# One transformer block on one core: x and the weights laid out turned by the host, a 128-row bias matmul, the output projection in pairs

## The chip, the cores and the metric

The kernel runs on one core of one Trainium2 chip. TensorE (PE, with its weight loads as PEld), VectorE (DVE), ScalarE (ACT), GpSimd (POOL) and the DMA queue of SyncE (SP) work from five instruction streams that wait for one another on semaphores. The metric is device time in microseconds (us), the median of several executions.

## The reference

A post-norm transformer block with linear attention on x of 8 x 1024 x 256 in float32, 16 heads of 16:

```
q, k = elu(x @ Wq.T + bq) + 1, elu(x @ Wk.T + bk) + 1;  v = x @ Wv.T + bv
KV = sum over s of k v (per batch and head);  Z = 1 / (q . sum(k) + 1e-6)
x1 = layernorm(x + (q KV Z) @ Wo.T + bo)
h = gelu(layernorm(x1)*g1 + c1 @ ternary(w1).T + b1)          # hidden 1024
out = layernorm(x1 + (layernorm(h)*g2 + c2) @ ternary(w2).T + b2)
ternary(w) = clip(round(w / s), -1, 1) * s,  s = mean |w|
```

## The kernel before

The 8192 rows are worked in 16 halves of 512 rows (half a sequence), four tiles of 128 rows each. Two halves share one key-value sum, which must be complete before either attends, so the queries, keys and values of half h + 2 are projected while half h goes through attention, the output projection, the first norm and the first feed-forward matmul, and half h - 1 through the second. Float32 matmuls are made of fp32r parts: each operand is split into a hi part (ACT rounds it) and a lo part (DVE subtracts the hi part), and hi*hi + lo*hi + hi*lo are added in PSUM.

All five streams are written out by hand, and each engine works in the order of its own list. `half(h)` is that list for one half in each engine's block; a loop runs halves 2 to 11, the others stand singly, and the last two are interleaved by hand. PSUM has three rings: T (three banks), M (two) and F (two), and a class `Uses` numbers the uses of each ring; a filler waits until the use that held the bank before is drained.

What the change touches, by lines of the profile:

- `turn` (L499): PE transposes of up to four 128x128 blocks into a T bank. Before, it turns the attention rows, z, gelu's output (for the second norm's statistics by DVE's bn_stats, L1064), and x (`turn_x`, eight for a half, between the third and the fourth `feed_1`). In the setup it also turns Wq, Wk, Wv, Wo (`turn_square`), w1, the vectors, and in half 0 w2.
- `hi_parts` (L838, ACT) and `lo_parts` (L1001, L1003, DVE) split what stands in a T bank. For x of half h + 3 they stand behind the gelu j = 3 and the g_lo j = 2 of half h.
- `project_q` (L516), `project_kv` (L528) and its last matmul (L530), which adds bk + 1 from two rows: `pe.matmul(M[bank][:, 0:E], ones_r[:], bk_parts[:], ...)` with 2 x 128 and 2 x 256 operands.
- `project_o` (L565): one 128-row tile in half an M bank, four a half; `make_y1` (L1084, L1087, DVE) adds x + bo of the tile to it and takes its statistics; then POOL's powers (L429, L430) and `make_z` (L1104).
- `feed_1` (L586), `make_gelu` (L867) and `make_g_hi` (L872) on ACT, `make_g_lo` (L1138) on DVE from two SBUF tensors, g and g_hi; `feed_2` (L604); `make_y2` (L1115).
- POOL, in one half: r1 (L429, L430), the second norm's r2 (L387), its mean rows into x1_e (L400, L404), `rows_plus_bo` of half h + 2 (x_bo = x_in + bo, L373, 128x1024), r3 of half h - 2 (L411, L413, L415), x1_e of half h (L439, and the addition of e_all, L444, 128x1024), and the output rows (L423).
- SP loads x of half h + 4 (512 KB) when x of h + 2 is turned and added to bo, and stores half h - 2.
- the setup: SP loads Wq, x, Wk, Wv, six vectors, w1, w2, x, Wo; PE turns them; DVE sums |w1| and |w2| (L1187), rounds and clips them (L1195, L1199), takes -1 as the floor on the way out of the T banks (L1231, L1237), and makes the bias rows `bk_parts` (L1174 to L1182, 2 x 256).

Of the kernel before, what the change touches and what calls it, by code (L numbers as in the profile page):

```python
# [27 lines left out]
F32R = mybir.dt.float32r  # L28
# [4 lines left out]
P = 128  # L33
# [31 lines left out]
def block_kernel(nc, x, Wq, bq, Wk, bk, Wv, bv, Wo, bo, ln1_g, ln1_b, w1, b1, ln2_g, ln2_b, w2, b2, out):  # L65
    B, S, E = x.shape
    HID = w1.shape[0]
# [42 lines left out]
    x_v = x.rearrange("b s e -> (b s) e").rearrange("(n p t) e -> p n t e", p=P, t=NT)  # L110
    out_v = out.rearrange("b s e -> (b s) e").rearrange("(n p t) e -> p n t e", p=P, t=NT)

    with ExitStack() as ctx:
# [15 lines left out]
        ones_r = sb("ones_r", [2, P], F32R)  # L129
# [25 lines left out]
        bk_parts = sb("bk_parts", [2, E], F32R)  # L155
# [17 lines left out]
        x_in = sb("x_in", [P, 2, NT, E])  # L173
# [118 lines left out]
        def _(sp):  # L292
            def load_x(h):
                sp.dma_start(x_in[:, h.par], x_v[:, h.at(1)]).then_inc(x_loaded[h.par], 16)

# [4 lines left out]
            load_x(Half(0))  # L300
            load_w(1, Wk)
            load_w(2, Wv)
            load_vectors(sp, (("b1", b1), ("g2", ln2_g), ("c2", ln2_b)))
# [189 lines left out]
        def _(pe):  # L493
# [146 lines left out]
            for t in range(NT):  # L640
                project_kv(t, mu)
# [818 lines left out]
```

## Time and profile before

| | |
|---|---|
| median of 3 executions | 693.12 us (692.5 to 695.46) |
| profiled execution, span from first to last instruction | 692.4 us (no other time is listed for it; the median lies 0.7 us above) |
| PE, DVE, ACT, POOL busy | 93%, 82%, 56%, 52% of the span |
| mean granted TensorE clock | 0.981 of full speed |
| DMA | 20.7 MB, 30 GB/s on average; 285 GB/s in the first 17 us |

A matmul's busy time overlaps the next one's, so the spacing of matmuls counts and not their sum. An idle time with a releaser behind it ("idle before <-DVE xt_lo") says which engine's result ended the wait; "issue" is time in which nothing that the profile shows was waited for.

### The profile page before, as it was taken

To read this page: it belongs to the slowest core of one execution; us is meant where nothing else is said; L and a number is where in the kernel's file an instruction comes from. 1 tells how busy PE (TensorE), PEld (TensorE's weight loads), DVE (VectorE), ACT (ScalarE), POOL (GpSimd) and SP (SyncE) were. 2 spreads that over 40 slices of the span, in tenths; PEclk is the share of its full clock that TensorE was granted. 3 is DMA by queue.
4 is the path that set the end of the run, shared out by engine and by line. 5 is a ranking of instruction groups with operands and counts; after the bars stand their busy time and mean duration, and the time that the engine had idled before them with its cause. 6 is when DMAs were issued, how large, how long until landed. Compare 5 with 4: busy or idle time off the path is not lost.

```text
span 692.4 us, 12674 instructions
## 1 busy us (share of the span) xinstructions
PE 647.3 (93%) x4055; PEld 549.6 (79%) x4055; DVE 564.5 (82%) x1390; ACT 389.2 (56%) x674; POOL 358.8 (52%) x460
## 2 busy tenths in 40 slices
PE   6998899999999999999999999999999999988795
PEld 4776678787887878788788878878887878977685
DVE  6676577889898789987898798987899787978887
ACT  4544557647574764658376574847566574704461
POOL 3104106249193755829374572928366391874763
PEclk9999999999999999999999999999999999999799
DMA  8100000001000010100000010000001000000002
GB/s 285 43 2 30 1 1 1 30 3 38 23 32 30 6 55 0 61 0 30 30 30 31 0 61 0 30 30 30 30 0 62 1 1 31 1 32 1 22 9 92
DMA packets 7678, 20.72 MB, mean 30 GB/s; under 512 B 704, under 2 KB 3168, under 8 KB 7648
## 3 DMA queue, kind: packets, MB, share of 16 engines
q1 hardware_dynamic: 7636, 20.33, 8.0%
q8 instruction: 17, 0.28, 0.2%
q14 instruction: 13, 0.11, 0.1%
q10 hardware_dynamic: 12, 0.00, 0.0%
HBM read 11.94 MB, written 8.39 MB: 29 GB/s over the span
## 4 chain that ended last, share of the span: by engine, by line
PE 64%; DVE 20%; issue 10%; ACT 3%; POOL 1%; DMA 1%; SPq 1%; DVEq 0%; ACTq 0%; POOLq 0%
PE M L528 14%; PE T L499 11%; PE M L604 10%; DVE g_lo L1138 9%; PE F L586 8%; PE M L565 7%; PE state L541 4%; DVE st L1064 4%; PE F L516 4%; PE M L530 3%; PE T L555 2%; ACT g_hi L872 2%; DVE xt_lo L1001 2%; DVE attn L1056 1%; DMA b_all<-in_L_ffn_b 1%
## 5 line engine op out<-in xcount | busy, mean ns | idle before, releaser
L1138 DVE SCALAR_TENSOR_TENSOR g_lo<-g,vec,g_hi 128x512 fp32r<-128x512 f32 x128 | 151.4, 1185 | 30.3 <-ACT g_hi L872 29.9
L867 ACT ACTIVATE g<-F,b_all,step 128x512 f32<-128x512 f32 x128 | 99.7, 779 | 87.0 <-PE F L586 86.6
L429 POOL TENSOR_TENSOR r<-var,minus_half 128x4 f32<-128x4 f32 x16 | 16.7, 1047 | 220.7 <-DVE var L1096 220.7
L604 PE MATMUL M<-w_t,g_hi 128*128 128x256 f32 x496 | 126.6, 291 | 2.9 <-DVE g_lo L1138 2.9
L604 PE MATMUL M<-w_t,g_lo 128*128 128x256 f32 x496 | 123.5, 286 | 0.0
L854 ACT ACTIVATE v_sb<-M 128x256 f32<-128x256 f32 x64 | 24.6, 385 | 152.4 <-PE M L530 152.4
L586 PE MATMUL F<-at_hi,w_t 128*128 128x512 f32 x256 | 109.1, 426 | 0.0
L586 PE MATMUL F<-at_lo,w_t 128*128 128x512 f32 x256 | 102.1, 399 | 0.0
L604 PEld LDWEIGHTS M<-w_t,g_hi 128*128 128x128 f32 x496 | 95.4, 192 | 4.6 <-DVE g_lo L1138 3.3
L604 PEld LDWEIGHTS M<-w_t,g_lo 128*128 128x128 f32 x496 | 95.1, 192 | 1.1
L1064 DVE BATCH_NORM_STATS2 st<-T 128x6 f32<-128x512 f32 x128 | 87.5, 687 | 10.1 <-PE T L499 10.1
L872 ACT ACTIVATE g_hi<-g,vec 128x512 fp32r<-128x512 f32 x128 | 89.6, 712 | 0.0
L499 PE MATMUL T<-ident,g 128*128 128x128 f32 x544 | 78.2, 277 | 8.4 <-DVE st L1064 3.8
L499 PEld LDWEIGHTS T<-ident,g 128*128 128x128 f32 x544 | 64.7, 143 | 24.7 <-issue 6.4
L528 PE MATMUL M<-wkv_hi,xt_hi 128*128 128x512 f32 x128 | 56.8, 444 | 2.1 <-DVE bk_parts L1182 2.1
L1018 DVE TENSOR_TENSOR k_sb<-exp_k,M 128x256 f32<-128x256 f32 x64 | 26.7, 417 | 38.2 <-ACT exp_k L860 38.2
L586 PEld LDWEIGHTS F<-at_hi,w_t 128*128 128x128 f32 x256 | 49.0, 191 | 7.4 <-ACT g L867 0.7
L586 PEld LDWEIGHTS F<-at_lo,w_t 128*128 128x128 f32 x256 | 49.1, 192 | 6.7
L555 PE MATMUL T<-kv,q_t 128*128 128x136 f32 x256 | 41.5, 297 | 13.5 <-DVE attn L1056 9.6
L555 PEld LDWEIGHTS T<-kv,q_t 128*128 128x128 f32 x256 | 34.8, 192 | 21.1 <-DVE attn L1056 12.2
L387 POOL TENSOR_TENSOR r<-var,minus_half 128x4 f32<-128x4 f32 x16 | 16.6, 1036 | 67.1 <-DVE minus_mean L1074 67.1
L404 POOL TENSOR_TENSOR x_e<-x_e,mean_rows 128x256 f32<-128x256 f32 x60 | 51.3, 866 | 0.0
(159 smaller groups left out, 1530.4 us busy)
## 6 DMA issues: line engine op xcount, KB each, us to landing
x_in<-in_L_attn_hidden_states SPq DMA_DIRECT2D x16, 512.0 KB, 3.3
out<-y SPq DMA_DIRECT2D x15, 512.0 KB, 2.6
g<-in_L_ffn_w SPq DMA_DIRECT2D x2, 1024.0 KB, 8.7
out<-y SPq DMA_DIRECT2D x2, 256.0 KB, 2.0
y<-in_L_attn_Wq SPq DMA_DIRECT2D x1, 256.0 KB, 2.7
z<-in_L_attn_Wk SPq DMA_DIRECT2D x1, 256.0 KB, 4.5
attn<-in_L_attn_Wv SPq DMA_DIRECT2D x1, 256.0 KB, 4.7
y<-in_L_attn_Wo SPq DMA_DIRECT2D x1, 256.0 KB, 10.5
```

The source lines that it names most:

```text
L404: pool.tensor_tensor(x1_e[:, h.par, t - 1], x1_e[:, h.par, t - 1], mean_rows[:, (t - 1) % 2], ALU.add).then_inc(x1_c_made, 1)
L499: mm = pe.transpose(T[bank][:, at * P:at * P + P], src, ident[:])
L516: mm = pe.matmul(F[bank][:], w[:, ec, c * P:c * P + P], xt[:, ec], start=(k == 0), stop=(k == 3 * EC - 1))
L528: pe.matmul(M[bank][:], xt[:, ec, t * P:t * P + P], w[:, ec], start=(k == 0), stop=False)
L555: mm = pe.matmul(T[bank][:, c * AW:c * AW + AW], q_t[:, h.par, c, t * P:t * P + P], kv[:, c], start=True, stop=True)
L565: mm = pe.matmul(M[bank][:, 0:E], a[:, ec, t * P:t * P + P], w[:, ec], start=(k == 0), stop=(k == 3 * EC - 1))
L586: mm = pe.matmul(F[bank][:], w1_t[:, ec, j * P:j * P + P], part[:, ec], start=(k == 0), stop=(k == 2 * EC - 1))
L604: mm = pe.matmul(rows[:, 0:E], part[:, h.par, j, t * P:t * P + P], w2_t[:, j], start=(j == 0 and part is g_hi), stop=(j == HC - 1 and part ...
L867: act.activation(g[:, j], F[bank][:], ACT.Gelu, scale=step[:, 0:1], bias=b1_all[:, j:j + 1]).then_inc(gelu_made, 1)
L872: act.activation(g_hi[:, h.par, j], g[:, j], ACT.Identity, scale=vcol("g2", j)).then_inc(g_hi_made, 1)
L1064: dve.bn_stats(st2[:, t, part], T[bank][:]).then_inc(t_drained, 1)
L1138: dve.scalar_tensor_tensor(g_lo[:, h.par, j], g[:, j], vcol("g2", j), f32(g_hi[:, h.par, j]), ALU.mult, ALU.subtract).then_inc(g_lo_made, 1)
```

## The change

Host: x is given a second time, turned (`x_turned`: for each half 128 x 2 x 512, the embedding in partitions), the weights are given turned, Wk and Wv joined in one array, and the six vectors as columns.

Steady halves: x no longer passes PE. SP loads the turned x of half h + 4 into `xt_raw` and the plain x of half h + 2 straight into `x_bo`, to which POOL adds bo in place. ACT takes x's hi part as one 128x1024 activation ahead of the Gelu table load; DVE takes the lo part as one 128x1024 subtraction where the two `lo_parts` stood. The key bias matmul has 128 rows, 126 of them zero. The output projection puts two tiles into one T bank; `make_y1` adds two tiles at once.

Setup: new order on every engine, below. x of half 1 is split into `at_hi`, `at_lo`, which are free then. w2's rounding moves into half 0, into the places where w2's transposes were clipped.

```diff
-    T_PRO, M_PRO, F_PRO = 17, 2 * NT, 2 * EC
+    OT = NT // 2
+    T_PRO, M_PRO, F_PRO = 2, 2 * NT, 2 * EC
-        T_AT.append(T_AT[n] + NT + 2 * EC + NT + EC * (n < NH - 3) + NT + 2 * (n == 0))
-        M_AT.append(M_AT[n] + (n >= 2) + NT * near + NT * (n < NH) + (NT - 1) * late)
+        T_AT.append(T_AT[n] + NT + EC + OT + NT * late + EC + 2 * (n == 0) + NT)
+        M_AT.append(M_AT[n] + (n >= 2) + NT * near + (NT - 1) * late)
+    def rows_used(h):
+        return T_AT[h.n] + 2 * T_PER * h.lap + NT + EC + (h.n >= 1) + OT
...
-        ones_r = sb("ones_r", [2, P], F32R)
+        ones_r = sb("ones_r", [P, P], F32R)
-        bk_parts = sb("bk_parts", [2, E], F32R)
+        bk_parts = sb("bk_parts", [P, E], F32R)
-        x_in = sb("x_in", [P, 2, NT, E])
+        xt_raw = sb("xt_raw", [P, 2, EC, TOK])
...
 # SP
+            def load_x(h):
+                sp.dma_start(x_bo[:, h.par], x_v[:, h.at(1)]).then_inc(x_loaded[h.par], 16)
+            def load_xt(h):
+                sp.dma_start(xt_raw[:, h.par], xt_v[:, h.at(1)]).then_inc(xt_loaded[h.par], 16)
+            sp.dma_start(wq_raw, wq).then_inc(w_loaded[0], 16)
+            load_xt(Half(0))
+            sp.dma_start(wkv_raw, wkv).then_inc(w_loaded[1], 16)
+            load_xt(Half(1))
+            sp.dma_start(w1_raw, w1.rearrange("p c h -> p (c h)")).then_inc(ffn_loaded[0], 16)
+            sp.dma_start(w2_raw, w2.rearrange("p j e -> p (j e)")).then_inc(ffn_loaded[1], 16)
             for dst, v in ((bv_all, bv), (bo_all, bo), (b2_all, b2)):
...
+            sp.dma_start(wo_raw, wo).then_inc(w_loaded[2], 16)
+            load_x(Half(0))
             load_x(Half(1))
+            for n in (2, 3):
+                sp.wait_ge(xt_made, n - 1)
+                load_xt(Half(n))
             def half(h):
                 if h.n + 4 < NH:
-                    sp.wait_ge(t_filled, T_AT[h.n] + 2 * T_PER * h.lap)
-                    sp.wait_ge(x_bo_made, h.at(1, 3))
-                    load_x(h.ahead(4))
+                    sp.wait_ge(xt_made, h.at(1, 3))
+                    load_xt(h.ahead(4))
+                if h.n < NH - 2:
+                    sp.wait_ge(t_drained, rows_used(h))
+                    load_x(h.ahead(2))
 # POOL: ones_r and bk_parts set first; rows_plus_bo in place
+                pool.tensor_tensor(x_bo[:, h.par], x_bo[:, h.par], bo_all[:, None, :].to_broadcast([P, NT, E]),
 # PE
+            def project_o(tu, at_hi=at_hi, at_lo=at_lo):
+                for i in range(OT):
+                    u, bank = tu.take()
+                    pe.wait_ge(t_drained, u - 2)
+                    for half_bank in range(2):
+                        t, k = 2 * i + half_bank, 0
...
+            pe.wait_ge(w_lo_made, 1)
+            pe.wait_ge(xt_made, 1)
             for c in range(EC):
                 project_q(Half(0), c, fu)
             pe.wait_ge(prep, PREP_BK)
+            pe.wait_ge(w_lo_made, 2)
             for t in range(NT):
                 project_kv(t, mu)
+            pe.wait_ge(xt_made, 2)
+            project_q(Half(1), 0, fu, at_hi, at_lo)
             pe.wait_ge(prep, PREP_ABS)
...
+            project_q(Half(1), 1, fu, at_hi, at_lo)
             sum_state(Half(0), NT)
+            for t in range(NT):
+                project_kv(t, mu, at_hi, at_lo)
             pe.wait_ge(prep, PREP_TERN1)
...
 # PE, half(h)
-                    pe.wait_ge(t_drained, tu.first - (NT if late else 0))
+                    pe.wait_ge(xt_made, h.at(1, 3))
-                    turn_w2(0, tu)
-                for t in range(NT):
-                    project_o(t, mu)
+                if h.n == 0:
+                    pe.wait_ge(w_lo_made, 3)
+                project_o(tu)
-                    if j == 2 and h.n < NH - 3:
-                        turn_x(h.ahead(3), tu)
 # ACT
+            def x_hi(h, dst):
+                act.wait_ge(xt_loaded[h.par], 16 * (h.n // 2 + 1) + 16 * h.lap)
+                act.activation(dst[:], xt_raw[:, h.par], ACT.Identity).then_inc(x_hi_made, 1)
...
                 hi_parts(h_hi_made, ht_hi, tu, scale="g1")
+                if h.n < NH - 3:
+                    x_hi(h.ahead(3), xt_hi)
                 act.activation(table[:, 0:1], ones[:, 0:1], ACT.Gelu)
-                    if j == 3 and h.n < NH - 3:
-                        hi_parts(x_hi_made, xt_hi, tu)
 # DVE
+                for i in range(OT):
+                    u, bank = tu.take()
+                    dve.wait_ge(t_filled, u + 1)
+                    dve.tensor_tensor(y1[:, 2 * i:2 * i + 2], T[bank][:].rearrange("p (t e) -> p t e", t=2),
+                                      x_bo[:, h.par, 2 * i:2 * i + 2], ALU.add).then_inc(t_drained, 1)
+                    dve.wait_ge(t_drained, u + 1)
+                    for t in (2 * i, 2 * i + 1):
+                        dve.bn_stats(st1[:, t], y1[:, t]).then_inc(ln1_step, 1)
+            def x_lo(h, hi, lo):
+                dve.wait_ge(x_hi_made, h.at(1, 1))
+                dve.tensor_tensor(lo[:], xt_raw[:, h.par], f32(hi[:]), ALU.subtract).then_inc(xt_made, 1)
+            def floor_w(w, dst):
+                settled()
+                done(dve.tensor_scalar(dst, w, -1.0, None, ALU.max))
...
                     if j == 2 and h.n < NH - 3:
-                        lo_parts(x_hi_made, h.ahead(3).at(EC), xt_hi, xt_lo, tu)
+                        x_lo(h.ahead(3), xt_hi, xt_lo)
 # DVE, half 0: in place of clip_w2(0) to clip_w2(3)
+            def first_half_step(i):
+                if i == 0:
+                    round_w(1, w2_raw)
...
+                elif i == 1:
+                    clip_w(w2_raw)
+                elif i == 2:
+                    floor_w(w2_raw, w2_t[:].rearrange("p j e -> p (j e)"))
...
```

In the new setup DVE's list is: the lo parts of Wq and of x of half 0, the vectors' columns, the bias rows, the lo parts of Wk and Wv and of x of half 1, the queries of half 0, then in turn the four half-sums of |w1| and |w2| and the four key tiles of half 0, the lo part of x of half 2, the queries of half 1, and in turn w1's rounding, clipping and floor and the key tiles of half 1, the lo part of Wo, and the second key-value sum.

## Rows read from the trace of the kernel before

**Rows 1.** The page: busy time and share of the span, by engine.
```profile
PE 647.3 (93%) x4055; PEld 549.6 (79%) x4055; DVE 564.5 (82%) x1390; ACT 389.2 (56%) x674; POOL 358.8 (52%) x460
```

**Rows 2.** Chain of waits in order of time: start, us, what.
```profile
41.78 1.91 PE state L541 x16
48.18 1.39 PE M L528 x6
91.36 1.39 PE M L528 x6
...
298.35 2.94 PE M L565 x24
...
315.65 0.87 PE T L499 x8
...
571.96 1.40 PE M L528 x6
```

**Rows 3.** Timeline of PE, one steady half: start, us, instruction [idle before].
```profile
292.89 0.40 PE L528 MATMUL M<-wkv_lo,xt_hi 128*128 128x512 f32 x1
...
293.53 1.09 PE L499 MATMUL T<-ident,attn 128*128 128x128 f32 x8
...
306.13 1.09 PE L499 MATMUL T<-ident,z 128*128 128x128 f32 x8
```

**Rows 4.** Timeline of DVE, the same half.
```profile
292.32 0.76 DVE L1056 TENSOR_TENSOR attn<-T,inv_den 128x256 f32<-128x256 f32 x2
...
301.67 0.74 DVE L1087 BATCH_NORM_STATS2 st<-y 128x6 f32<-128x256 f32 x2
...
304.28 1.37 DVE L1104 TENSOR_SCALAR z<-y,mv,r 128x256 f32<-128x256 f32 x4
...
314.27 0.75 DVE L1138 SCALAR_TENSOR_TENSOR g_lo<-g,vec,g_hi 128x512 fp32r<-128x512 f32 x1
...
318.92 2.21 DVE L1138 SCALAR_TENSOR_TENSOR g_lo<-g,vec,g_hi 128x512 fp32r<-128x512 f32 x1 [0.21 <-ACT g_hi L872]
321.06 1.28 DVE L1001 TENSOR_TENSOR xt_lo<-T,xt_hi 128x512 fp32r<-128x512 f32 x2
...
326.71 2.27 DVE L1138 SCALAR_TENSOR_TENSOR g_lo<-g,vec,g_hi 128x512 fp32r<-128x512 f32 x1
```

**Rows 5.** Timeline of POOL, the same half.
```profile
310.16 1.01 POOL L387 TENSOR_TENSOR r<-var,minus_half 128x4 f32<-128x4 f32 x1 [4.18 <-DVE minus_mean L1074]
...
317.73 2.86 POOL L373 TENSOR_TENSOR x_bo<-x_in,bo_all 128x1024 f32<-128x1024 f32 x1
320.55 1.47 POOL L411 TENSOR_TENSOR r<-var,minus_half 128x4 f32<-128x4 f32 x1
...
325.72 2.71 POOL L444 TENSOR_TENSOR x_e<-x_e,e_all 128x1024 f32<-128x1024 f32 x1
```

**Rows 6.** Groups by line and shape: busy, mean ns | idle before, releaser.
```profile
L528 PEld LDWEIGHTS M<-wkv_hi,xt_lo 128*128 128x128 f32 x128 | 24.5, 192 | 3.0
...
L530 PEld LDWEIGHTS M<-bk_parts,ones_r 2*128 2x128 f32 x64 | 11.7, 183 | 23.4 <-issue 23.4
```

**Rows 7.** Timeline of ACT, the same half.
```profile
311.98 1.64 ACT L867 ACTIVATE g<-F,b_all,step 128x512 f32<-128x512 f32 x2 [1.87 <-PE F L586]
...
318.79 1.08 ACT L838 ACTIVATE xt_hi<-T 128x512 fp32r<-128x512 f32 x2
```

**Rows 8.** Groups by line and shape: DVE's clip of a weight.
```profile
L1199 DVE TENSOR_SCALAR g<-g 128x2048 f32<-128x2048 f32 x2 | 2.4, 1217 | 0.0
```

**Rows 9.** DMA issues: count, KB each, median us from issue to landing.
```profile
x_in<-in_L_attn_hidden_states SPq DMA_DIRECT2D x16, 512.0 KB, 3.3
...
g<-in_L_ffn_w SPq DMA_DIRECT2D x2, 1024.0 KB, 8.7
```

**Rows 10.** Timeline of DVE in the setup.
```profile
10.56 2.37 DVE L1178 CAST bk_parts<-attn 2x256 fp32r<-2x256 f32 x1
```

**Rows 11.** One stretch of the setup: engines busy, clock, DMA share, GB/s.
```profile
14.00:16.00 2.00, 2.00 (x6) 1.35 (x6) 2.00 (x2) 0.00 (x0) 0.00 (x0) 0.56 1.02 396
```

More of the change, by code:

```diff
@@ L788, in _ @@
             pe.wait_ge(t_drained, a_turned)
-            for t in range(NT):
-                project_o(t, mu)
+            project_o(tu)
             attend(b, 0, tu)
@@ L804, in _ @@
                     pe.wait_ge(t_drained, a_turned)
-                    for t in range(NT):
-                        project_o(t, mu, xt_hi, xt_lo)
+                    project_o(tu, xt_hi, xt_lo)
                 if j >= 4:
@@ L894, in _ @@
                 keys_values(Half(0), t, mu)
+            x_hi(Half(2), xt_hi)
             tu.take()
-            hi_parts(x_hi_made, xt_hi, tu)
-            weight_hi(wo_hi[:])
-            for _ in range(4):
-                tu.take()
             for c in range(EC):
                 exps_q(Half(1), c, fu)
+            weight_hi(2, wo_hi[:], wo_raw)
             for t in range(NT):
                 keys_values(Half(1), t, mu)
-            hi_parts(x_hi_made, xt_hi, tu)
+            tu.take()
             act.wait_ge(prep, PREP_END)
@@ L917, in half @@
                 hi_parts(a_hi_made, at_hi, tu)
-                for t in range(NT):
+                for t in range(OT + NT * late):
                     tu.take()
@@ L922, in half @@
                     exps_q(h.ahead(2), 1, fu)
-                for t in range(NT):
-                    mu.take()
-                if near:
                     keys_values(h.ahead(2), 2, mu)
@@ L928, in half @@
                 hi_parts(h_hi_made, ht_hi, tu, scale="g1")
-                if h.n == 0:
-                    for _ in range(2):
-                        tu.take()
+                if h.n < NH - 3:
+                    x_hi(h.ahead(3), xt_hi)
                 act.activation(table[:, 0:1], ones[:, 0:1], ACT.Gelu)
@@ L1181, in _ @@
             settled()
-            done(dve.scalar_tensor_tensor(bk_parts[:], f32(bk_parts[:]), row_sign[:], bk_last[:], ALU.mult, ALU.add))
+            done(dve.scalar_tensor_tensor(bk_parts[0:2, :], f32(bk_parts[0:2, :]), row_sign[:], bk_last[:], ALU.mult,
+                                          ALU.add))
             assert steps[0] == PREP_BK
+            dve.wait_ge(w_loaded[1], 16)
+            weight_lo(1, wkv_raw, wkv_hi[:], wkv_lo[:])
+            dve.wait_ge(xt_loaded[1], 16)
+            x_lo(Half(1), at_hi, at_lo)
             def sum_abs(i, w, first, end):
@@ L1210, in _ @@
             assert steps[0] == PREP_ABS
-            make_k(Half(0), 2, mu)
-            make_k(Half(0), 3, mu)
+            dve.wait_ge(xt_loaded[0], 32)
+            x_lo(Half(2), xt_hi, xt_lo)
+            make_q(Half(1), 0, fu)
             u, bank = tu.take()
@@ L1220, in _ @@
             done(dve.reciprocal(step[:], quant[:]))
-            lo_parts(x_hi_made, EC, xt_hi, xt_lo, tu)
+            make_q(Half(1), 1, fu)
             round_w(0, w1_raw)
-            weight_lo(4, wo_hi[:], wo_lo[:])
+            make_k(Half(1), 0, mu)
             clip_w(w1_raw)
-            assert steps[0] == PREP_TERN1
-            def clip_w1(ec):
-                for q in range(2):
-                    u, bank = tu.take()
-                    dve.wait_ge(t_filled, u + 1)
-                    dve.tensor_scalar(w1_t[:, ec, q * 512:q * 512 + 512], T[bank][:], -1.0, None,
-                                      ALU.max).then_inc(t_drained, 1)
@@ L1234, in clip_w2 @@
-            def clip_w2(q, tu):
-                u, bank = tu.take()
-                dve.wait_ge(t_filled, u + 1)
-                dve.tensor_scalar(w2_t[:, 2 * q:2 * q + 2], T[bank][:].rearrange("p (i e) -> p i e", i=2), -1.0, None,
-                                  ALU.max).then_inc(t_drained, 1)
-            for c in range(EC):
-                make_q(Half(1), c, fu)
-            done(dve.tensor_copy(gc2_hi[:], gc2[:]))
-            done(dve.tensor_copy(c1_parts[:, :, 0], vec[:, VEC["c1"][0]:VEC["c1"][0] + EC]))
```

291 lines of the change are left out of this document (119 added, 172 removed).

## The prediction

> **What bounds the kernel now.** I read the page first: PE is busy for 93% of the span, DVE for 82%, POOL for 52% [rows 1]. Shares of the whole span do not say which engine sets a half, so next I read the chain of waits over the run. It shows three parts. The setup ends with the second key-value sum at 41.78 + 1.91 = 43.69 us. Half 0 runs from 48.18 to 91.36, 43.2 us. Thirteen halves, 1 to 13, follow; from 91.36 to 571.96 there are twelve of them at 40.05 us each [rows 2]. The last two halves end the run.
>
> Then the engines' timelines of one steady half, about 290 to 330 us. Up to 317 us the chain is on PE: groups follow each other without a gap, and DVE's results are there a little ahead of PE (the attention rows are done at 292.32 + 0.76 = 293.08, PE takes them at 293.53; z is done at 304.28 + 1.37 = 305.65, PE takes it at 306.13) [rows 3, 4]. From 317 us the chain is on DVE and POOL. POOL works without a pause from 310.16, released by DVE's second-norm moments, to 325.72 + 2.71 = 328.43 and beyond [rows 5]. Twice there a g_lo, which takes 0.75 us at 314.27, takes 2.21 and 2.27 us [rows 4]: the first stands at DVE while POOL adds bo (317.73 to 320.59) and ends 0.54 us after it, the second while POOL adds e_all (325.72 to 328.43) and ends 0.55 us after it [rows 4, 5]. g_lo reads two SBUF tensors; xt_lo between the two, which reads a PSUM bank and one SBUF tensor, takes the undisturbed 1.28 us for two. So a steady half is a loop: PE up to the z transposes, DVE to the moments, 18.3 us of POOL to the end of the e_all add, two g_lo, the next attention, PE again. What PE saves beyond the z transposes saves nothing by itself.
>
> **The bias matmul.** The 2-row weight loads are preceded by idle time of PE's load side that no other engine ends, 23.4 us over 64 of them or 0.36 us each; of the 128 loads of the lo parts of x, with 128 rows, it is 3.0 us in all [rows 6]. From the last projection matmul before it (292.89) to the transposes after it (293.53) is 0.64 us [rows 3]. A 512-column matmul is spaced 1.39 / 6 = 0.23 us [rows 2], a 256-column one half of that, 0.12: with a 128-row load that goes under the matmul before it like all others, 0.35 us. Gain 0.29 us each, four a half, bounds 0 (the load is no better hidden) and 0.36 (all idle goes). I take 0.29, since 128-row loads are as good as hidden. The Trainium skill's TensorE: Matmul & The Clock Gate, Part 3, "What overlaps and what doesn't", says that a weight load overlaps a running matmul only where the row group differs. By that rule nothing is won here, which is the second rival; the trace disagrees with it, since 128-row loads run under 128-row matmuls.
>
> **The x transposes.** Eight transposes between the third and fourth feed_1 go, 0.87 us of PE (at 315.65) [rows 2]. They lie ahead of the DVE and POOL stretch by only one g_lo, and that one (318.92) waits for POOL's bo add in any case. I count them at nothing; bounds 0 and 0.87. The hi part on ACT (318.79, 1.08 us) goes out of the gelu loop to the place ahead of the table load. There ACT has 1.87 us without work before the first gelu [rows 7]. It becomes one 128x1024 activation from SBUF, 1.08 us as the two now: hidden; without that cover it would cost its 1.08.
>
> **x_lo.** It becomes one 128x1024 subtraction of two SBUF tensors at the place of the two xt_lo, right behind the g_lo that POOL's bo add holds up. Its own time I take as 1.2 us, as now. New is that it meets POOL like g_lo does. If POOL's r3 power (320.55, 1.47 us) gets in first, x_lo waits for some tenths and POOL's next small steps wait for its end: 0.2 us on POOL's chain. If x_lo goes first, the power starts 1.2 us later. Bounds 0.2 and 1.2, and 1.5 (2.27 less 0.75) if it is itself held as g_lo is; middle 0.6. The Trainium skill's SBUF — State Buffer, "Who interferes with whom", says that a DVE instruction with two SBUF inputs and a GpSimd instruction that reads SBUF exclude each other for the whole instruction. The trace agrees on the two long g_lo; that rule speaks against moving x out of PSUM, and the last rival is its price.
>
> **Output projection in pairs.** 24 matmuls stay; they end at 298.35 + 2.94 = 301.29 [rows 2]. Now y1's additions and statistics end at 301.67 + 0.74 = 302.41 [rows 4]. After, a pair is one 128x512 addition, half of xt_lo's 1.28 or 0.64 us, and two statistics, 0.74 together, and the second pair starts when the last matmul is done: 301.29 + 0.64 + 0.74 = 302.67, 0.25 later against PE than now. The gelu transposes t = 2 and 3 now wait until the pairs are drained (a new wait on PE; behind it stand the keys of t = 2 and 3): the second pair is drained about when PE arrives, cost 0 to 0.1. Nothing else in M waits for y1 any more.
>
> **DMA.** x comes twice, 16 more loads of 512 KB, each 3.3 us to landing [rows 9]. SP issues xt of h+4 when x_lo of h+2 is made, x of h+2 when y1's second pair is drained, then the store; behind the x load stand the store (made at the half's end, 29 us later) and the next xt load, needed a half later still. The bo add comes 15 us behind the x load's issue. Hidden.
>
> **Sum of a steady half.** Two biases ahead of the projection: the projection 0.58 us earlier. y1's end 0.58 - 0.25 = 0.33 earlier, and after DVE and POOL's power so is z: 305.32. PE, with four biases less, would be there at 304.97, so it waits, and turns z at 305.4, 0.73 earlier. The moments wait for z's path through ACT and DVE and for ACT's work on the last keys, which come 1.16 earlier: between 0.73 and 1.16, I take 0.95, and with them POOL's chain. Less x_lo's 0.6: 0.35 a half. If POOL falls back by over 1 us, the late g_lo slips ahead of the e_all add instead of behind it and some 0.7 stays. Between 0.35, 0.7 and the 0.75 of the better order I take 0.6: 13 x 0.6 = 7.8 us; bounds -0.55 (0.95 less 1.5) and 0.95 as far as this loop sets the pace.
>
> **Setup.** Before, PE turned four weight squares, x three times, w1 and the vectors: 57 transposes, and waited for a 2.37 us conversion of the 2x256 key bias, which lay under POOL's bo add (at 10.56) [rows 10]. After, added up forward: x's turned copy lands near 5 us (its 3.3 us behind 1.3), one activation and one subtraction of 128x1024 split it by 7.3. PE has done nothing by then. In the stretch after PE waited for the bias, the granted clock was 0.56, near the lower of its two levels, 1.2 of 2.4 GHz [rows 11], so the first 12 query matmuls may take twice their 0.23 us, 5.5 in all: 12.8. Four key tiles at 1.39 + 0.12 between DVE's four sums of |w|: 19. The 12 query matmuls of half 1, the sum of |w| and 16 state matmuls, 2.8 + 0.3 + 1.9: 24. Four key tiles, 6.0, with w1's rounding (three DVE passes over 128x2048 at 1.22 [rows 8]) between them, 0.7 of wait: 30.7. Then 16 small matmuls and the second state sum, 3.6: 34.3. That is 9.4 us before 43.69; bounds 6 (w1, 8.7 us to landing [rows 9], and DVE hold the keys up) and 11 (PE stays at full clock). Half 0 loses 16 w2 transposes but DVE does w2's three passes there, one of them ahead of z: gain 0.5 (0 to 1.5). In the last two halves attention's banks wait for y1's pairs where M's banks waited for y1 before: nothing that I can put a sign to, 1 either way.
>
> **Total.** 692.4 of the profiled span less 7.8, 9.4 and 0.5 is 674.7; the median of the runs is 0.7 above the span, so 675.4. I say 675.
>
> **Rivals.** *The loop is pinned by POOL*: x_lo costs what the biases bring (0.95, near the 1.2 of the worse order), and only the setup and half 0 gain: 692.4 - 9.9 + 0.7 = 683. For it: the held g_lo in every steady half. Against: POOL itself starts on moments that come earlier. Chance 0.3. *The 2-row load was not the reason*: the biases bring nothing, y1's 0.25 moves z back by nearly as much, ACT's earlier end gives it back, and x_lo's 0.6 is paid: 13 x 0.6 = 7.8 of loss against 9.9, so 691, no change. Against: the idle time stands ahead of these loads alone. Chance 0.05. *PE's whole saving counts*, 1.16 + 0.87 a half, if DVE and POOL move with PE: 13 x 2.03 = 26.4 and 9.9: 657. Against: the held g_lo. Chance 0.1. *x_lo and POOL hold each other up*: place, right behind the bo add; price, up to 1.5 us for x_lo held plus 1.2 us for POOL's power behind it, 2.7 - 0.95 = 1.75 a half, 23 us less the setup's 9.9: 706. It decides from 1.7 us a half on, where the setup's gain is eaten (13 x 0.75 = 9.8). For it: g_lo's 2.27; against: the power is short, and g_lo passes between POOL's smaller steps with 0.75. Chance 0.05. The forecast, 675 with its own range 668 to 680: 0.5.
>
> **Range and chances.** 662 leaves out most of the third rival, 687 the last: 662 to 687. Faster by over 0.5%: 0.89; within 0.5% (about 3.5 us, what a measurement of this kernel can tell from no change): 0.06; slower: 0.05.
>
> **What would show it.** The second state sum near 34 us. The 2x256 bias matmul, now with 128 rows, spaced 0.12 and its load without idle time. Steady halves near 39.4 us. x_lo near 1.2 us; above 1.6, or the r3 power above 2, it is the lock that costs. z taken by PE with a short wait on DVE. Two g_lo a half still above 2 us. The forecast is wrong if a steady half stays above 39.9 or falls below 38.6, or if the setup ends after 38.

## The result, and the profile after

The kernel after takes 673.44 us (672.54 to 674.01), the kernel before beside it 693.09 (692.5 to 695.46): ratio 0.9707, 95% interval 0.9687 to 0.9727. The profiled span goes from 692.4 to 671.5 us. 675 was forecast, 662 to 687 its range. The total came out, several of its terms did not, and that is what the experiments are about.

The page of the kernel after, engines and chain of waits:

```profile
PE 610.0 (91%) x3878; PEld 529.5 (79%) x3878; DVE 559.3 (83%) x1335; ACT 386.7 (58%) x657; POOL 364.1 (54%) x461
...
PE 47%; DVE 33%; issue 13%; ACT 4%; POOL 1%; DMA 1%; DVEq 0%; ACTq 0%; SPq 0%; POOLq 0%
```

PE has 37 us less work than in [rows 1], the others about what they had. The chain of waits, in order of time (start, us, what):

```profile
7.49 5.12 PE F L516 x12
...
33.85 1.91 PE state L541 x16
40.33 1.39 PE M L528 x6
...
55.58 2.39 DVE pick L1228 x2
...
83.57 1.39 PE M L528 x6
...
125.05 1.39 PE M L528 x6
...
164.29 1.38 PE M L528 x6
...
203.19 1.39 PE M L528 x6
```

Against [rows 2]: the second state sum ends at 33.85 + 1.91 = 35.76 (43.69 before). Half 0 is the stretch from 40.33 to 83.57, 43.2 us, as long as before, and `pick`, two instructions on 2 x 128, stands in the chain with 2.39 us. Half 1, to 125.05, takes 41.5; the next 39.24 and 38.90. So a steady pair is 78.14, 39.07 a half, against 40.05.

TensorE, the steady half from 321 us (timeline: start, us, instruction, [idle before]):

```profile
321.58 0.40 PE L528 MATMUL M<-wkv_lo,xt_hi 128*128 128x512 f32 x1
321.81 0.28 PE L530 MATMUL M<-bk_parts,ones_r 128*128 128x256 f32 x1
321.93 1.05 PE L504 MATMUL T<-ident,attn 128*128 128x128 f32 x8
...
334.09 1.19 PE L504 MATMUL T<-ident,z 128*128 128x128 f32 x8 [0.42 <-DVE z L1059]
```

The bias matmul, 0.64 us from the matmul before it to the transposes in [rows 3], now takes 0.35, and its weight load has lost its idle time: 2.6 us over 64 loads where [rows 6] had 23.4.

```profile
L530 PEld LDWEIGHTS M<-bk_parts,ones_r 128*128 128x128 f32 x64 | 12.0, 188 | 2.6
```

PE now waits 0.42 us for z. VectorE and GpSimd in the same half:

```profile
332.59 1.37 DVE L1059 TENSOR_SCALAR z<-y,mv,r 128x256 f32<-128x256 f32 x4
...
346.44 2.41 DVE L1093 SCALAR_TENSOR_TENSOR g_lo<-g,vec,g_hi 128x512 fp32r<-128x512 f32 x1
348.77 1.22 DVE L1115 TENSOR_TENSOR xt_lo<-xt_raw,xt_hi 128x1024 fp32r<-128x1024 f32 x1
...
354.35 2.25 DVE L1093 SCALAR_TENSOR_TENSOR g_lo<-g,vec,g_hi 128x512 fp32r<-128x512 f32 x1
```

```profile
337.84 1.01 POOL L391 TENSOR_TENSOR r<-var,minus_half 128x4 f32<-128x4 f32 x1 [3.54 <-DVE minus_mean L1029]
...
345.45 2.85 POOL L377 TENSOR_TENSOR x_bo<-x_bo,bo_all 128x1024 f32<-128x1024 f32 x1
348.26 1.47 POOL L415 TENSOR_TENSOR r<-var,minus_half 128x4 f32<-128x4 f32 x1
349.80 0.24 POOL L417 TENSOR_TENSOR mean_r<-mv,r 128x4 f32<-128x4 f32 x1
...
353.37 2.68 POOL L448 TENSOR_TENSOR x_e<-x_e,e_all 128x1024 f32<-128x1024 f32 x1
```

The picture of [rows 4, 5] again: POOL works without a pause from the moments on, and the two g_lo beside its 128x1024 adds take 2.41 and 2.25 us. x_lo takes 1.22. POOL's chain from the r2 power to the end of the e_all add is 353.37 + 2.68 - 337.84 = 18.21 us; before it was 18.27. The halves after are of two sorts in turn, 38.90 and 39.24 long. The half shown is of the shorter sort. In the half before it, from 282.68, the g_lo beside x + bo takes 3.01, and x_lo falls on POOL's small step behind the r3 power, which then takes 1.29 instead of 0.24 (timelines of DVE and POOL):

```profile
305.90 3.01 DVE L1093 SCALAR_TENSOR_TENSOR g_lo<-g,vec,g_hi 128x512 fp32r<-128x512 f32 x1 [1.79 <-ACT g_hi L833]
...
309.88 1.21 DVE L1115 TENSOR_TENSOR xt_lo<-xt_raw,xt_hi 128x1024 fp32r<-128x1024 f32 x1
```

```profile
309.86 1.29 POOL L417 TENSOR_TENSOR mean_r<-mv,r 128x4 f32<-128x4 f32 x1
```

POOL's chain there is 314.47 + 2.68 - 298.58 = 18.57 us.

All kernels of this study are compared by the starts of the attention's transposes on PE, of which every half has one group (321.93 above). "Steady" is the mean of the 11 halves 2 to 12, "rest" what follows half 13. Times in us, one profiled execution each.

| kernel | median | first one | half 0 | half 1 | steady | half 13 | rest |
|---|---|---|---|---|---|---|---|
| before | 693.1 | 49.82 | 43.17 | 40.61 | 40.00 | 45.10 | 73.70 |
| after | 673.4 | 41.68 | 43.24 | 41.48 | 39.05 | 44.23 | 71.28 |
| before + bias (e1) | 673.9 | 47.81 | 40.51 | 39.40 | 38.82 | 42.58 | 73.23 |
| after - bias (e2) | 689.1 | 43.49 | 45.42 | 42.49 | 40.01 | 46.01 | 71.71 |
| + dummy transposes (e3) | 673.5 | 42.35 | 43.32 | 41.52 | 39.06 | 44.12 | 71.31 |
| x + bo moved (e4) | 668.4 | 43.71 | 44.48 | 41.32 | 38.11 | 45.86 | 71.35 |
| e_all add moved (e5) | 655.5 | 42.78 | 43.71 | 39.97 | 37.73 | 40.57 | 74.08 |
| both adds moved (e6) | 640.5 | 42.76 | 38.88 | 36.72 | 36.69 | 42.95 | 72.74 |
| half 0 reordered (e7) | 667.5 | 42.61 | 36.91 | 40.00 | 39.06 | 43.80 | 72.63 |
| e6 and e7 (e8) | 636.6 | 41.43 | 34.74 | 36.69 | 36.68 | 42.95 | 72.86 |
| two biases of four (e9) | 677.9 | 43.15 | 43.39 | 41.78 | 39.27 | 44.60 | 71.39 |
| e8 + 48 small matmuls (e10) | 639.2 | 46.00 | 35.16 | 36.72 | 36.73 | 43.78 | 73.76 |
| e8 + dummy transposes (e11) | 646.4 | 42.13 | 36.18 | 37.55 | 37.60 | 44.21 | 71.30 |
| e8 + six wide matmuls (e12) | 634.3 | 41.94 | 35.16 | 36.68 | 36.69 | 43.00 | 72.74 |

The kernels after and e3 to e8 have the same setup, and their first group starts between 41.43 and 43.71: in that column differences up to 2.3 us say nothing. The steady halves of one kernel agree within 0.5.

### The profile page after: what moved, and what is told of

Its sections match the earlier page's. It is cut to its first block, busy times and chain, and to the rows that moved or that the text cites. A ratio compares the mean times of both kernels' runs of the same rounds, so it can differ in the third digit from the quotient of the medians.

```text
span 671.5 us, 12005 instructions
## 1 busy us (share of the span) xinstructions
PE 610.0 (91%) x3878; PEld 529.5 (79%) x3878; DVE 559.3 (83%) x1335; ACT 386.7 (58%) x657; POOL 364.1 (54%) x461
## 4 chain that ended last, share of the span: by engine, by line
PE 47%; DVE 33%; issue 13%; ACT 4%; POOL 1%; DMA 1%; DVEq 0%; ACTq 0%; SPq 0%; POOLq 0%
PE M L607 11%; DVE g_lo L1093 9%; PE F L589 7%; PE M L528 6%; PE T L504 6%; DVE st L1019 5%; PE state L541 4%; PE F L516 4%; PE T L567 3%; DVE y L1038 3%; DVE z L1059 3%; DVE st L1042 3%; PE T L555 2%; ACT g_hi L833 2%; DVE y L1070 2%
## 5 line engine op out<-in xcount | busy, mean ns | idle before, releaser
L1093 DVE SCALAR_TENSOR_TENSOR g_lo<-g,vec,g_hi 128x512 fp32r<-128x512 f32 x128 | 153.3, 1199 | 28.2 <-ACT g_hi L833 28.0
L433 POOL TENSOR_TENSOR r<-var,minus_half 128x4 f32<-128x4 f32 x16 | 17.4, 1090 | 200.1 <-DVE var L1051 200.1
L589 PE MATMUL F<-at_hi,w_t 128*128 128x512 f32 x256 | 107.1, 418 | 0.0
L504 PE MATMUL T<-ident,g 128*128 128x128 f32 x512 | 75.0, 276 | 9.5 <-DVE st L1019 8.7
L504 PEld LDWEIGHTS T<-ident,g 128*128 128x128 f32 x512 | 60.0, 141 | 27.3 <-issue 9.2
L555 PE MATMUL T<-kv,q_t 128*128 128x136 f32 x256 | 44.9, 304 | 16.6 <-DVE attn L1011 9.5
L528 PE MATMUL M<-wkv_hi,xt_hi 128*128 128x512 f32 x120 | 50.8, 423 | 0.7 <-DVE k_sb L973 0.7
L377 POOL TENSOR_TENSOR x_bo<-x_bo,bo_all 128x1024 f32<-128x1024 f32 x16 | 42.0, 2630 | 15.0 <-DMA x_bo<-in_x 14.9
L448 POOL TENSOR_TENSOR x_e<-x_e,e_all 128x1024 f32<-128x1024 f32 x16 | 41.7, 2604 | 13.6 <-DVE e_all L1242 12.3
L408 POOL TENSOR_TENSOR x_e<-x_e,mean_rows 128x256 f32<-128x256 f32 x60 | 48.8, 823 | 0.0
```

Source lines behind the costliest of these rows:

```text
L377: pool.tensor_tensor(x_bo[:, h.par], x_bo[:, h.par], bo_all[:, None, :].to_broadcast([P, NT, E]), ALU.add).then_inc(x_bo_made, 1)
L408: pool.tensor_tensor(x1_e[:, h.par, t - 1], x1_e[:, h.par, t - 1], mean_rows[:, (t - 1) % 2], ALU.add).then_inc(x1_c_made, 1)
L448: pool.tensor_tensor(x1_e[:, h.par], x1_e[:, h.par], e_all[:, None, :].to_broadcast([P, NT, E]), ALU.add).then_inc(x1_e_made, 1)
L504: mm = pe.transpose(T[bank][:, at * P:at * P + P], src, ident[:])
L528: pe.matmul(M[bank][:], xt[:, ec, t * P:t * P + P], w[:, ec], start=(k == 0), stop=False)
L555: mm = pe.matmul(T[bank][:, c * AW:c * AW + AW], q_t[:, h.par, c, t * P:t * P + P], kv[:, c], start=True, stop=True)
```

## The experiments

### The bias matmul alone, and everything but it (e1, e2)

e1 is the kernel before with the bias operands widened, e2 the kernel after with them narrow:

```diff
-        ones_r = sb("ones_r", [2, P], F32R)
+        ones_r = sb("ones_r", [P, P], F32R)
-        bk_parts = sb("bk_parts", [2, E], F32R)
+        bk_parts = sb("bk_parts", [P, E], F32R)      # set to 0; rows 0 and 1 written as before
```

> The kernel before with the 128-row bias matmul alone; nothing else of the change. Theory (the pace of a half is set by the loop from the attention's transposes over the first projections, z, the moments, GpSimd's chain and the held g_lo; only the two bias matmuls ahead of the output projection lie on it): bias matmuls 0.12 us apart with their loads hidden, 13 steady halves at 2 x 0.29 = 0.58 us less, 7.5 us, and 0 to 2 us in the setup: 683 to 686 us. Rival 1 (TensorE's own work sets the pace: all four count): 4 x 0.29 in 14 halves and 8 x 0.29 in the setup, 18.6 us less: 674.5. Rival 2 (the two rows are not what keeps the load in the open): no change, 693.

> The kernel after with the 2-row bias matmul back. Theory (loop): kv0 and kv1's two bias matmuls delay the projection by 0.58 us, kv2's and kv3's use up the 0.42 us in which TensorE waits for z and 0.16 more: 0.58 to 0.75 us per half in 13 halves, 681 to 684 us. Rival 1 (TensorE's work sets the pace): 18.6 us more, 692. Rival 2 (the row count does not matter): 673.4.

e1: 673.91 us, ratio 0.9722 (0.9684 to 0.976). e2: 689.1, ratio 0.993 (0.9903 to 0.9956). e1 is at the first rival's number, e2 nearer to it than to the loop theory's: the bias matmul alone is worth as much as the whole change, and without it the rest is worth 0.7%. e1's steady halves are 1.18 us shorter than before, the 4 x 0.29 = 1.16 of all four biases, and e2's are those of before to 0.01. In e1, TensorE meets z with a shorter wait than in the kernel after, and only in every second half (timeline of PE, e1):

```profile
333.50 0.39 PE L529 MATMUL M<-wkv_lo,xt_hi 128*128 128x512 f32 x1
333.73 0.28 PE L531 MATMUL M<-bk_parts,ones_r 128*128 128x256 f32 x1
334.19 1.08 PE L500 MATMUL T<-ident,z 128*128 128x128 f32 x7 [0.18 <-DVE z L1105]
```

0.42 - 0.18 = 0.24 is what the forecast took for y1 by pairs (0.25), and 1.18 - 0.95 = 0.23 is what the kernel after is behind e1 per half. That the pairs are the cause fits in size and place; they were not undone alone. All four biases can count, since in the kernel before all four stand in one stretch of PE without a wait, from the attention rows (291.17, after a wait of 0.77) to z; that TensorE's work counts everywhere does not follow, as e3 shows.

### Two of the four biases (e9)

```diff
+                rows = 2 if t >= 2 else P
-                pe.matmul(M[bank][:, 0:E], ones_r[:], bk_parts[:], ...)
+                pe.matmul(M[bank][:, 0:E], ones_r[0:rows], bk_parts[0:rows], ...)
```

> The kernel after with 128 rows for the biases of key tiles 0 and 1 and 2 rows for those of tiles 2 and 3. The forecast's step (only the two ahead of the output projection count): steady halves 39.1 to 39.25 us, 674 to 676. Rival (all four lie on the loop until TensorE meets the end of z, a wait of 0.42 us now): the two give 0.58 of the 0.93 us between 40.0 and 39.07, and 4 x 0.36 less idle in the setup is lost as well: 39.3 to 39.45, 677 to 680.

677.93 us, ratio 0.9764 (0.9736 to 0.9791): the rival's time, but steady halves of 39.27, 0.02 above the forecast's range and 0.03 below the rival's. Of the 0.96 between 40.01 (e2) and 39.05, the two ahead of the projection bring 0.74, the two behind it 0.22. PE no longer waits for z in this kernel, and turns z 0.1 later than in the kernel after. The wait is not all of it: POOL's r2 is released 16.28 us behind the attention's transposes, 0.38 later than in the kernel after (15.90), and POOL's chain takes 18.20 in every half, where the kernel after has 18.21 and 18.57 in turn. So the later two bring the moments 0.38 forward, and the chain's 0.36 in every second half takes about half of that back. Both theories are half right. The remaining 2 us of the time lie in the setup (1.5, within what the setup varies) and the other halves.

### The x transposes (e3, e11)

Eight transposes of the identity into the F bank of the fourth feed_1, where x was turned; nobody reads them:

```diff
+                if j == 3 and h.n < NH - 3:
+                    for _ in range(EC):
+                        for t in range(NT):
+                            pe.transpose(F[bank][:, t * P:t * P + P], ident[:], ident[:])
```

> The kernel after with eight 128x128 transposes of the identity put back where x was turned before (ahead of the fourth group of feed_1, in 13 halves; nobody reads them). Theory (loop; this stretch of TensorE lies beside GpSimd's chain and the held g_lo): within 2 us of 673.4. Rival (TensorE's work sets the pace): 0.87 us x 13 = 11 us more, 685.

673.51 us, ratio 0.9702 (0.9671 to 0.9732): nothing, as forecast. The waits of PE stay what they were in the kernel after (0.42 for z, 0.75 to 0.77 for the attention rows; timeline of PE, e3):

```profile
334.89 1.19 PE L504 MATMUL T<-ident,z 128*128 128x128 f32 x8 [0.42 <-DVE z L1063]
...
359.58 0.73 PE L555 MATMUL T<-kv,q_t 128*128 128x136 f32 x4 [0.77 <-DVE attn L1015]
```

### GpSimd's two adds (e4, e5, e6)

If the g_lo held by POOL end the half, moving the 128x1024 adds must shorten it. e4 moves x + bo, e5 the e_all add, e6 both:

```diff
 # e4, POOL half(h)
+                if h.n >= 1:
+                    rows_plus_bo(h.ahead(1))
                 power1(h)
...
-                if h.n < NH - 2:
-                    rows_plus_bo(h.ahead(2))
...
 # e6, in place of e4's
+                if h.n >= 1:
+                    pool.wait_ge(attn_step, h.at(2 * NT, 2))
+                    add_e(h.ahead(-1))
+                    rows_plus_bo(h.ahead(1))
                 power1(h)
 # e5; add_e is the e_all add of first_rows
                 first_rows(h)
                 if h.n >= 2:
                     make_out(h.ahead(-2))
+                add_e(h)
```

> The kernel after with GpSimd's x + bo of 2.85 us taken out of the chain between the second power and the third, and put at the head of the next half, where GpSimd idles 11 us. Theory (GpSimd's chain and the g_lo that it holds set when a half ends): the e_all add ends 2.8 us sooner and the 2.4 us g_lo beside the x + bo goes to about 0.8; ScalarE's last g_hi at 353.6 in the half from 321.9 (end of the half's g_lo now 357.9) bounds the gain at about 3 us: 2 to 3 us per half in 13 halves, 635 to 650 us. Rival 1 (TensorE's own work, some 35 to 36 us a half without waits, is within 1 us of the pace): 0 to 1 us per half, 660 to 673. Rival 2 (the add in its new place holds VectorE at the attention and y1 instead): 673 or more.

> The kernel after with GpSimd's e_all add (128x1024, 2.7 us, at 353.4 in the half from 321.9) put behind the output rows of the same half, so that x + bo keeps its place and only the add beside the last held g_lo goes. Theory (a 128x1024 add on GpSimd holds a g_lo on VectorE, 2.25 us against 0.75; tensor_scalar rows of 128x256 do not): the g_lo beside it falls to about 0.8 to 1.0, the half ends 1.2 to 1.5 us sooner, 13 halves, 654 to 659 us. Rival (the output rows hold it as the add did, or TensorE has no more to give): 670 to 674.

> The kernel after with both adds (the e_all add of the half that ends, x + bo of the next) at the head of the next half on GpSimd, behind a wait for VectorE's first denominators; the last peeled half keeps both where they were. Theory: no 128x1024 add lies beside a g_lo any more; the attends' wait of 1.16 us on VectorE that is left with x + bo moved alone (steady halves of 38.1) goes too: 36.6 to 37.2 us per steady half against 39.07, 23 to 30 us less: 643 to 651. Rival (TensorE's own work pins the half at 38): 662 to 666, as with x + bo moved alone.

e4: 668.44 us, ratio 0.9619 (0.9569 to 0.9668), far short of the expected 635 to 650 and in the first rival's range, whose ground, TensorE's own work, e6 refutes. The first held g_lo is gone (0.75), the second is not (timeline of DVE, e4):

```profile
344.40 0.75 DVE L1094 SCALAR_TENSOR_TENSOR g_lo<-g,vec,g_hi 128x512 fp32r<-128x512 f32 x1
345.06 1.22 DVE L1116 TENSOR_TENSOR xt_lo<-xt_raw,xt_hi 128x1024 fp32r<-128x1024 f32 x1
346.89 0.77 DVE L1094 SCALAR_TENSOR_TENSOR g_lo<-g,vec,g_hi 128x512 fp32r<-128x512 f32 x1 [0.61 <-ACT g_hi L834]
...
350.08 2.27 DVE L1094 SCALAR_TENSOR_TENSOR g_lo<-g,vec,g_hi 128x512 fp32r<-128x512 f32 x1
```

The freed time runs into ACT: the g_lo behind x_lo now waits 0.61 for its g_hi, and the e_all add, 2.2 us earlier in the half, still holds one. 0.94 per steady half is what is left, and the setup, half 0 and half 13 are 2.0, 1.2 and 1.6 longer; e6 leaves the adds of the last peeled half where they were.

e5: 655.5 us, ratio 0.945 (0.9425 to 0.9476), as expected: 1.32 per steady half. The g_lo that met the add now meets the output rows, four tensor_scalar of 128x256 in 3.11 us, and takes 0.75 to 0.89, while the one beside x + bo stays at 2.4 to 3.0 (timelines of DVE and POOL, e5):

```profile
347.88 0.75 DVE L1098 SCALAR_TENSOR_TENSOR g_lo<-g,vec,g_hi 128x512 fp32r<-128x512 f32 x1
349.16 0.89 DVE L1098 SCALAR_TENSOR_TENSOR g_lo<-g,vec,g_hi 128x512 fp32r<-128x512 f32 x1
```

```profile
347.38 3.11 POOL L427 TENSOR_SCALAR y<-y,r,shift 128x256 f32<-128x256 f32 x4
350.45 2.38 POOL L450 TENSOR_TENSOR x_e<-x_e,e_all 128x1024 f32<-128x1024 f32 x1
```

e6: 640.51 us, ratio 0.9236 (0.9211 to 0.9261), better than expected; steady halves of 36.69. PE takes 71% of the chain of waits (47% in the kernel after). So the pace after was set by the adds, and what set it next is TensorE.

### Half 0 (e7), and both edits (e8)

The new prologue moved w2's three passes and `pick` into half 0. There the kernel after shows (timeline of DVE, then of PE):

```profile
51.27 1.22 DVE L1158 TENSOR_SCALAR g<-g 128x2048 f32<-128x2048 f32 x1
52.63 1.38 DVE L1059 TENSOR_SCALAR z<-y,mv,r 128x256 f32<-128x256 f32 x4
53.92 1.22 DVE L1162 TENSOR_SCALAR w_t<-g 128x2048 fp32r<-128x2048 f32 x1
...
55.50 2.47 DVE L1228 TENSOR_SCALAR pick<-ones,ident 2x128 f32<-2x128 f32 x2
...
58.24 1.39 DVE L958 SCALAR_TENSOR_TENSOR at_lo<-T,vec,at_hi 128x512 fp32r<-128x512 f32 x2
```

```profile
54.07 1.09 PE L504 MATMUL T<-ident,z 128*128 128x128 f32 x8 [2.61 <-DVE z L1059]
59.69 0.37 PE L649 MATMUL T<-w_t,gc_hi 128*2 128x256 f32 x1 [4.53 <-DVE at_lo L958]
59.86 0.41 PE L649 MATMUL T<-w_t,gc_lo 128*2 128x256 f32 x1
60.07 0.41 PE L649 MATMUL T<-w_t,gc_hi 128*2 128x256 f32 x1
```

PE waits 2.61 and 4.53 us for DVE, and then its 256-column matmuls are 0.21 apart. The windows of that stretch give a granted clock of 0.70 and 0.60 of full speed (54 to 60 and 60 to 64 us), which lies between the two levels, so part of the time was at 1.2 GHz. e7 puts clip, floor and pick behind ht_lo, where DVE waits for PE and ACT anyhow, and w2_times_rows and spread_rows on PE two feed_1 later (DVE's make_ce_rows and make_ce, not printed here, follow them behind the g_lo j = 0 and j = 3):

```diff
 # PE
-                    w2_times_rows(tu)                  # ahead of the state sum
+                    if h.n == 0 and j == 1:
+                        w2_times_rows(tu)
-                    if h.n == 0 and j == 1:
+                    if h.n == 0 and j == 3:
                         spread_rows(tu)
 # DVE: first_half_step(1), (2), (3) leave their places beside z for here
                 lo_parts(h_hi_made, h.at(EC), ht_hi, ht_lo, tu, scale="g1")
+                    for i in (1, 2, 3):
+                        first_half_step(i)
```

> The kernel after with VectorE's clip, floor and pick of half 0 put behind ht_lo, and w2_times_rows and spread_rows on TensorE two feed_1 groups later. Theory (the new prologue moved w2's passes into half 0, where they delay z and ht_lo, and TensorE, which waits 2.6 and 4.5 us for these, is then granted 0.60 to 0.70 of its clock): half 0 goes from 43.2 us to 39 to 40.5, 669 to 671 us. Rival (w2's passes are hidden there, half 0 is bound by GpSimd or ScalarE): 673 to 674.

> Both of these edits together. If they add, 639 to 649 us (3 us under both adds moved); if the first halves are bound by something that the two share, no better than the better of the two.

e7: 667.47 us, ratio 0.9618 (0.9579 to 0.9657), half 0 at 36.91: 6.3 us less, more than expected, and the clock stays up too (1.00 in every window from 42 to 79.5 us; the same matmuls 0.12 apart; timeline of PE, e7):

```profile
60.75 0.28 PE L649 MATMUL T<-w_t,gc_hi 128*2 128x256 f32 x1 [1.43 <-DVE pick L1230]
60.86 0.28 PE L649 MATMUL T<-w_t,gc_lo 128*2 128x256 f32 x1
```

e8: 636.6 us, ratio 0.918 (0.9155 to 0.9205). The gains of e6 (32.9) and e7 (6.0) nearly add: 36.8. In its steady half no g_lo takes over 1.05 us, and PE has one wait left, 0.42 for z.

> The kernel of both adds and half 0 together, with the eight transposes of the identity put back where x was turned before. Theory (with the adds away TensorE sets the pace of a half, so that now its 0.87 us count): 13 x 0.87 = 11.3 us more, 645 to 648, steady halves 37.5. Rival (they are hidden as in the kernel after): 636 to 638.

646.37 us, ratio 0.9307 (0.9278 to 0.9337): the transposes that cost nothing in e3 cost 9.8 us here, 0.92 per steady half. Taking x off TensorE pays only once GpSimd's adds are out of the way.

### TensorE's first matmuls (e10, e12)

In the kernel after, the 12 first query matmuls took 5.12 us, although the windows from 4 to 14 us give a granted clock of 1.00.

```diff
 # e10
+            pe.wait_ge(setup_made, 2)
+            for _ in range(48):
+                pe.matmul(F[1][:, 0:P], ones_r[:], ones_r[:], start=True, stop=True)
 # e12
+            pe.wait_ge(w_hi_made, 1)
+            for _ in range(6):
+                pe.matmul(F[1][:], wq_hi[:, 0, 0:P], wq_hi[:].rearrange("p c e -> p (c e)"), start=True, stop=True)
             pe.wait_ge(setup_made, SETUP)
```

> The kernel of both adds and half 0 together, with 48 matmuls of 128 columns on ones ahead of the first query matmuls, while TensorE waits for x (nobody reads them). Theory (the first 12 query matmuls take 5.12 us in the kernel after, 0.43 each against 0.23 later, because TensorE has stood idle): they go to 2.8 to 3 us, the setup ends 0.5 to 2.3 us sooner (the sums of |w| may wait for the weights instead), 634 to 636. Rival (they wait for data): no change.

> The kernel of both adds and half 0 together, with six 512-column matmuls on the hi part of Wq (nobody reads them) between its completion near 4.7 us and the first query matmuls at 7.5. The 48 small ones before did not bring the spacing down (0.22 us each for 128 columns, and six query matmuls behind them still 0.43 apart). Theory (the spacing of 0.43 ends some 4.4 us after dense work begins, as at 11.9 in the kernel after, started at 7.5): it ends near 9.1, the 12 query matmuls take 3.5 to 4 us, the first half's attention begins 1 to 1.4 us sooner, 635 to 636. Rival (the slow stretch belongs to the place, not to TensorE's idle time before): 5.1 us as before, 636.6.

e10: 639.23 us, ratio 0.92 (0.9173 to 0.9228), a miss twice over: the 48 matmuls took 10.5 us, 0.22 each, which delayed everything by 4, and the query matmuls behind them were still 0.43 apart at first. e12: 634.26 us, ratio 0.9141 (0.911 to 0.9172; e8's interval overlaps it). Timeline of PE, e12:

```profile
4.71 2.93 PE L625 MATMUL F<-wq_hi 128*128 128x512 f32 x6 [4.71 <-ACT wq_hi L854]
7.64 0.77 PE L526 MATMUL F<-xt_hi,wq_hi 128*128 128x512 f32 x1
8.21 0.63 PE L526 MATMUL F<-xt_lo,wq_hi 128*128 128x512 f32 x1
8.63 0.63 PE L526 MATMUL F<-xt_hi,wq_lo 128*128 128x512 f32 x1
9.06 0.61 PE L526 MATMUL F<-xt_hi,wq_hi 128*128 128x512 f32 x1
9.49 0.41 PE L526 MATMUL F<-xt_lo,wq_hi 128*128 128x512 f32 x1
9.74 0.39 PE L526 MATMUL F<-xt_hi,wq_lo 128*128 128x512 f32 x1
```

The spacing falls to 0.23 at 9.49 (9.1 expected, 11.4 in e8), and the 12 take 11.37 - 7.64 = 3.73 us. The first key-value sum starts at 22.06, 0.8 sooner than e8's; by the first attention nothing of it is left (41.94 against 41.43), since the second sum runs at a granted clock of 0.53 (34 to 37 us) and takes 3.21 us for 2.03. So the slow start depends on what TensorE did before and not on the data; a gain by e12's edit is not established.

## Why the prediction was right in the total and not in its terms

Of the span's 20.9 us, the steady halves give 11 x 0.95 = 10.4, the stretch to the first attention 8.1, half 13 0.9, what follows it 2.4; half 0 gives 0 and half 1 takes 0.9. The forecast had 17.7 by other shares: 7.8 for halves 1 to 13, which gave 10.4, 9.4 for the setup, 0.5 for half 0 and nothing for the end. The misses have both signs, and that they left the span only 3.2 us off is luck.

- **Bias matmul**: 0.29 us each, its load hidden: right (0.35 measured). The Trainium skill's TensorE: Matmul & The Clock Gate, Part 3, "What overlaps and what doesn't", ties the overlap to different row groups. The trace disagrees: 128-row loads behind 128-row matmuls are hidden (2.6 us idle in 64). The 2-row loads between them are the ones in the open (23.2 in e2).
- **Which of the four count**: "only two" held in the kernel after to 0.74 and 0.22 (e9); but it isn't a property of the loop. Where y1 was not yet paired, all four counted (e1).
- **x_lo's 0.6 on POOL's chain**: the term of the steady half that was mis-sized. Before, POOL's r2 was released 16.63 us behind the attention's transposes, and from the end of the e_all add to the next transposes were 5.08; after, 15.90 and 4.80. So POOL's chain starts 1.0 us earlier round the loop, where 0.95 was forecast for the moments. Of that 0.3 is lost in every second half, where x_lo holds the small step up to 1.29 (chain of 18.57 against 18.27), and nothing in the others (18.21), 0.1 in the mean instead of 0.6. That is the milder of the two orders that the forecast weighed, the power first (0.2 on the small steps behind it); the power takes the same 1.47 as before.
- **Half 1**, 0.9 longer than before and 2.1 longer than in e1, has no r3 power, and x_lo meets POOL's rows there, 4.59 us against 3.07 in e1 (timeline of POOL, half 1 of the kernel after). That is the smaller part: e7 has the same rows at 4.67, and its half 1 takes 40.00. The other 1.5 us are the clock. After a wait of 2.03 us PE is granted 0.66 from 120 to 124 us, and from that wait to the next transposes it takes 6.49 us; in e7, after a wait of 2.10 in the same place, it is granted 1.00 and takes 4.91.

```profile
111.66 4.59 POOL L443 TENSOR_SCALAR x_e<-y,r,shift 128x256 f32<-128x256 f32 x4
```

- **x transposes at nothing, x_hi hidden, DMA hidden, y1's pairs 0.25, PE waiting for z**: as forecast (e3 for the first; the timelines of the steady half have no wait on a load).
- **Setup, 9.4**: 7.9 by the state sum; the 8.1 by the attention's first transposes is from the column that varies by 2.3. The queries started at 7.49 and gave way to the keys at 12.43 (7.3 and 12.8 forecast). From there the list fell behind: the first key-value sum ended 1.0 late at 25.0, the second 1.5 late at 35.8. DVE's x_lo for half 2, which takes 2.27 us beside POOL's x + bo, lies in that stretch.
- **Half 0, a gain of 0.5**: mis-sized. w2's passes and the held pick cost up to 6.3 us there (e7), as z and ht_lo are behind them and the clock falls after PE's waits (0.70 and 0.60 granted, 1.00 in e7). Against e1, the change lost 2.7 us here and 2.1 in half 1.
- **The end, 0**: 2.4 and half 13's 0.9 more came. The windows show a lower clock for a shorter time (0.50 and 0.78 in 630 to 640 us, where before had 0.50 and 0.55 in 650 to 660); no run took this apart.
- **The rival "PE's whole saving counts"** was half true: of the biases in e1, and of the transposes only with the adds moved (e11). **"Pinned by POOL"** named the right engine, as e4 to e6 show, but not that POOL starts on moments that come earlier.

So as large a gain could have been had with two changed shapes and a memset (e1). The other parts paid 6.1 us into the setup, and half 0, half 1, half 13 and the steady halves took 2.7, 2.1, 1.7 and 2.5 back; 2.0 more came at the end, and the sum, against e1's span of 670.6, is 0.9 us of loss. The medians, 673.4 and 673.9, do not tell the two kernels apart.

## What to carry to other kernels

Change one operand's shape alone before a rewrite: the cheapest edit here gained as much as the whole rewrite. Where a GpSimd instruction over many columns runs beside a VectorE instruction that reads two SBUF tensors, put it where VectorE reads PSUM; moving two such adds was worth more than the change under study (640.5 against 673.4). Work off a full engine pays only when that engine ends the stretch, and a long idle time on TensorE can be paid again in the clock behind it (half 0 and half 1 here; the 0.42 us for z in the steady halves are not).

## What the runs showed of the hardware

- A 128x512 g_lo takes 0.75 us alone and 1.8 to 3.0 beside a GpSimd add over 128x1024: in both sorts of half of the kernel after it ends 0.55 us behind the add. Beside GpSimd's instructions on 128x256 it takes 1.0 to 1.3 (tensor_tensor) or 0.75 to 0.98 (tensor_scalar). The Trainium skill's SBUF — State Buffer, "Who interferes with whom", lets the first comer hold the shared ports for its whole instruction; the trace agrees where the add starts well ahead (345.45 against 346.44), while at 305.94 and 305.90 the starts do not tell who came first. In these figures the price goes with the length of the single GpSimd instruction.
- It works the other way too: GpSimd's 128x4 step behind the r3 power takes 0.24 us, and 1.29 where a 128x1024 x_lo of two SBUF tensors runs.
- Two tensor_scalar of 2 x 128 (pick) took 2.47 us beside such an add and 0.69 in e4, beside GpSimd's rows of 128x256.
- At the start, the recorded granted clock is 1.00 while 512-column matmuls are 0.43 us apart. In the kernel before they were 0.43 apart where the record gave 0.56, near the lower level [rows 11], and later they are 0.23 apart at 1.00: at the start the spacing, and not the record, shows the lower level.
- A 128-column fp32r matmul took 0.22 us there (e10), half of the 0.43 that 512 columns took, not a quarter.
